# Causal attention with an FP4 feed-forward layer on eight cores: whole-unit DMA transposes, and the weights' rounding on VectorE

### Which function is being tuned?

```python
scores = einsum('bhtd,bhsd->bhts', q, k) * scale + bias      # 16 heads of 64, relative bias, T = 2048, C = 128
scores = where(causal, scores, -inf)
out = einsum('bhts,bhsd->bhtd', softmax(scores), v)
x = layernorm(x + out @ Wp + bp)

def fp4_linear(x, w):                                        # blocks of 16 along the last dimension
    return einsum('bsk,nk->bsn', fp4_quant_dequant(x), fp4_quant_dequant(w))

h = silu(fp4_linear(x, w_gate)) * fp4_linear(x, w_up)        # 128 -> 352
x = layernorm(x + fp4_linear(h, w_down))                     # 352 -> 128
```

### What does the change do?

The transposes of a unit are no longer sent in groups of at most eight tiles and for each part apart. A unit of up to eight tiles is turned by one transpose for both parts, a larger one by one transpose for each part: 48 in all. For this the two parts of a unit lie side by side in the rings, and a unit has a whole place in the turned ring, which is free again when its former unit is weighed. ScalarE and GpSimd still work in pieces of at most eight tiles. A place in the ring of rows is written again when both parts of its former unit are turned. The weights' rounding is done by VectorE alone, at steps 30 to 42, and no longer by VectorE and GpSimd at units 8 to 12.

```diff
@@ -59,9 +59,9 @@
 EXP_LAG, REC_LAG, VECTOR_LAG = 1, 5, 5
 SUM_LAG, SPREAD_LAG = 2, 1
 QUAD = 4
-HI_STEP, LO_STEP, GROUP = 4, 8, 8
+HI_STEP, LO_STEP, PIECE_TILES, JOINED = 4, 8, 8, 8
 FRING, RRING, TRING = 48, 48, 48
-TURNS = 12
+TURN_SEMS = 24
 LOW_VECTOR = []
 LN_TOP = 15 * math.log(2.0)
 
@@ -101,34 +101,37 @@
 TILE_AT = [sum(blocks_of(x) for x in range(u)) for u in range(NU + 1)]
 
 
-def groups_of(u):
+def pieces_of(u):
 
     n = blocks_of(u)
-    parts = -(-n // GROUP)
-    cuts = {n * k // parts for k in range(parts + 1)} | {k for k in range(1, n) if (TILE_AT[u] + k) % TRING == 0}
-    cuts = sorted(cuts)
+    parts = -(-n // PIECE_TILES)
+    cuts = [n * k // parts for k in range(parts + 1)]
     return [(u, a, b) for a, b in zip(cuts, cuts[1:])]
 
 
-GROUPS = [g for u in range(NU) for g in groups_of(u)]
-GROUP_NO = {g: n for n, g in enumerate(GROUPS)}
-
-
-def steps_of(group):
-
-    u, a, b = group
-    return [(u, part, list(range(c, min(c + size, b)))) for part, size in ((0, HI_STEP), (1, LO_STEP)) for c in range(a, b, size)]
-
-
-STEPS = [x for g in GROUPS for x in steps_of(g)]
+PIECES = [x for u in range(NU) for x in pieces_of(u)]
+PIECE_NO = {x: n for n, x in enumerate(PIECES)}
+
+
+def turns_of(u):
+
+    return [(u, 0, 2)] if blocks_of(u) <= JOINED else [(u, 0, 1), (u, 1, 2)]
+
+
+TURNS = [x for u in range(NU) for x in turns_of(u)]
+TURN_NO = {(u, part): n for n, (u, a, b) in enumerate(TURNS) for part in range(a, b)}
+
+
+def steps_of(u):
+
+    n = blocks_of(u)
+    return [(u, part, list(range(c, min(c + size, n)))) for part, size in ((0, HI_STEP), (1, LO_STEP)) for c in range(0, n, size)]
+
+
+STEPS = [x for u in range(NU) for x in steps_of(u)]
 FIRST_STEP = [next(n for n, x in enumerate(STEPS) if x[0] == u) for u in range(NU)]
 LAST_STEP = [max(n for n, x in enumerate(STEPS) if x[0] == u) for u in range(NU)]
 HALF_STEP = LAST_STEP[NU // 2 - 1]
-
-
-def steps_through(part, tile):
-
-    return 1 + max(k for k, (u, _, tiles) in enumerate(x for x in STEPS if x[1] == part) if TILE_AT[u] + tiles[0] <= tile)
 
 
 def place(room):
@@ -145,6 +148,7 @@
 
 F_AT, F_BEFORE = place(FRING)
 R_AT, R_BEFORE = place(RRING)
+T_AT, T_BEFORE = place(TRING)
 
 
 def low_owner(u):
@@ -152,7 +156,7 @@
     return 1 if u in LOW_VECTOR else 0
 
 
-LOWS = [sum(len(groups_of(x)) for x in range(u + 1) if low_owner(x) == low_owner(u)) for u in range(NU)]
+LOWS = [sum(len(pieces_of(x)) for x in range(u + 1) if low_owner(x) == low_owner(u)) for u in range(NU)]
 
 
 def events():
@@ -191,8 +195,7 @@
 G_HIGH_AT, G_LOW_AT = {1: [4], 3: [5], 7: [6], 9: [7]}, {2: [4], 4: [5], 8: [6], 12: [7]}
 WT_AT = {48: 0, 56: 1, 64: 2}
 
-W_VECTOR_AT = {8: 0, 10: 1, 20: 2}
-W_POOL_AT = {8: 0, 10: 1, 11: 2, 12: 3}
+W_VECTOR_AT = {30: 0, 33: 1, 36: 2, 39: 3, 42: 4}
 
 STAGES = [("attend", 5), ("stats_x", 1), ("root_x", 0), ("norm_x", 6), ("most_x", 1), ("scale_x", 0), ("magic_x", 0), ("round_x", 6),
           ("turn_x", 4), ("keep_x", 0), ("gate", 8), ("silu", 0), ("open", 6), ("up", 3), ("gated", 0), ("most_hid", 1),
@@ -248,8 +251,8 @@
         g16 = sb("g_parts", [P, 2, NT, H, QB], F16)
         wvp = sb("wv_wp", [P, H, C])
         probs = sb("probs", [P, FRING * P])
-        rows = sb("probs_rows", [P, 2, RRING * P], F16)
-        turned = sb("probs_turned", [P, 2, TRING, P], F16)
+        rows = sb("probs_rows", [P, 2 * RRING * P], F16)
+        turned = sb("probs_turned", [P, 2 * TRING, P], F16)
         spread = sb("recs_spread", [P, QUAD * P])
         cmax = sb("chunk_max", [P, 4, 6])
         umax = sb("unit_max", [P, 4])
@@ -289,10 +292,9 @@
             sem(n) for n in ("scores_ps", "scores_copied", "max_ready", "bias_ready", "exp_done", "rec_done"))
         hi_done, u_done, spread_ps, spread_rd = (sem(n) for n in ("hi_done", "u_done", "spread_ps", "spread_rd"))
         lo_done = [sem(f"lo_done_{n}") for n in ("pool", "vector")]
-        step_done = [sem(f"{part}_step_done") for part in ("hi", "lo")]
-        turned_in = [[sem(f"{part}_turned{n}") for n in range(TURNS)] for part in ("hi", "lo")]
-        w_inv, w_over, w_magic, w_steps, w_quant, wt_ps, wt_rd = (
-            sem(n) for n in ("w_inv_rd", "w_over_scale", "w_magic_rd", "w_steps", "w_quant", "wt_ps", "wt_rd"))
+        weighed = sem("unit_weighed")
+        turned_in = [sem(f"turned{n}") for n in range(TURN_SEMS)]
+        w_quant, wt_ps, wt_rd = (sem(n) for n in ("w_quant", "wt_ps", "wt_rd"))
         xb_ready = sem("xb_ready")
         att_ps, var_rd, std_rd, zn_rd = (sem(n) for n in ("att_ps", "var_rd", "std_rd", "zn_rd"))
         xa_rd, x_abs, ha_rd, h_abs = (sem(n) for n in ("xa_rd", "x_abs", "ha_rd", "h_abs"))
@@ -337,7 +339,8 @@
             return probs[:, P * F_AT[u] + a:P * F_AT[u] + a + w]
 
         def row_cols(u, part, a, w):
-            return rows[:, part, P * R_AT[u] + a:P * R_AT[u] + a + w]
+            at = P * (2 * R_AT[u] + part * blocks_of(u)) + a
+            return rows[:, at:at + w]
 
         def low_wait(engine, u):
 
@@ -389,45 +392,42 @@
             p = p_cols(u, 0, P * blocks_of(u))
             act.activation(p, p, ACT.Exp, bias=nbias[:, u:u + 1], scale=e_scale, accum_out=sums[:, u:u + 1]).then_inc(exp_done, 1)
 
-        def turned_wait(engine, part, n):
-
-            engine.wait_ge(turned_in[part][n % TURNS], 16 * (n // TURNS + 1))
+        def turned_wait(engine, u, part):
+
+            n = TURN_NO[u, part]
+            engine.wait_ge(turned_in[n % TURN_SEMS], 16 * (n // TURN_SEMS + 1))
 
         def unit_high(act, u):
 
             act.wait_ge(exp_done, u + 1)
             if R_BEFORE[u] is not None:
-                low_wait(act, R_BEFORE[u])
-                for group in groups_of(R_BEFORE[u]):
-                    turned_wait(act, 0, GROUP_NO[group])
-            for _, a, b in groups_of(u):
+                turned_wait(act, R_BEFORE[u], 0)
+                turned_wait(act, R_BEFORE[u], 1)
+            for _, a, b in pieces_of(u):
                 col, w = P * a, P * (b - a)
                 act.activation(row_cols(u, 0, col, w), p_cols(u, col, w), ACT.Copy).then_inc(hi_done, 1)
 
         def unit_low(engine, u):
 
-            if R_BEFORE[u] is not None:
-                for group in groups_of(R_BEFORE[u]):
-                    turned_wait(engine, 1, GROUP_NO[group])
-            for _, a, b in groups_of(u):
+            for _, a, b in pieces_of(u):
                 col, w = P * a, P * (b - a)
-                engine.wait_ge(hi_done, GROUP_NO[u, a, b] + 1)
+                engine.wait_ge(hi_done, PIECE_NO[u, a, b] + 1)
                 engine.tensor_tensor(row_cols(u, 1, col, w), p_cols(u, col, w), row_cols(u, 0, col, w),
                                      ALU.subtract).then_inc(lo_done[low_owner(u)], 1)
 
-        def turn_group(sp, group, part):
-
-            u, a, b = group
-            k = groups_of(u).index(group)
-            if part == 0:
-                sp.wait_ge(hi_done, GROUP_NO[group] + 1)
-            else:
-                sp.wait_ge(lo_done[low_owner(u)], LOWS[u] - len(groups_of(u)) + k + 1)
-            if TILE_AT[u] + b > TRING:
-                sp.wait_ge(step_done[part], steps_through(part, TILE_AT[u] + b - 1 - TRING))
-            at = (TILE_AT[u] + a) % TRING
-            sp.dma_start_transpose(turned[:, part, at:at + b - a, :],
-                                   row_cols(u, part, P * a, P * (b - a))).then_inc(turned_in[part][GROUP_NO[group] % TURNS], 16)
+        def turn_unit(sp, n):
+
+            u, first, last = TURNS[n]
+            if first == 0:
+                sp.wait_ge(hi_done, PIECE_NO[pieces_of(u)[-1]] + 1)
+                if T_BEFORE[u] is not None:
+                    sp.wait_ge(weighed, T_BEFORE[u] + 1)
+            if last == 2:
+                low_wait(sp, u)
+            blocks, parts = blocks_of(u), last - first
+            at = 2 * T_AT[u] + first * blocks
+            sp.dma_start_transpose(turned[:, at:at + parts * blocks, :],
+                                   row_cols(u, first, 0, P * parts * blocks)).then_inc(turned_in[n % TURN_SEMS], 16)
 
         def unit_reciprocal(v, u):
             v.wait_ge(exp_done, u + 1)
@@ -468,21 +467,22 @@
                     pe.wait_ge(u_done, b - 1)
                 else:
                     pe.wait_ge(g_low, 6 + b)
-            if (u, part, tiles[0]) in STARTS:
-                turned_wait(pe, part, STARTS[u, part, tiles[0]])
+            if tiles[0] == 0:
+                turned_wait(pe, u, part)
             at = P * place_of(u)
             out = u_bank[b % 2][:, at:at + P]
             for j in tiles:
-                moving = turned[:, part, (TILE_AT[u] + j) % TRING, :]
+                moving = turned[:, 2 * T_AT[u] + part * blocks_of(u) + j, :]
                 last = pe.matmul(out, xk16[:, 0, j, :], moving, start=part == j == 0, stop=part == 1 and j == blocks_of(u) - 1)
                 if part == 0:
                     last = pe.matmul(out, xk16[:, 1, j, :], moving, start=False, stop=False)
```

(54 more changed lines are left out.)

### What did one profiled run look like?

How to read it: one execution, slowest core, us unless ns; L and a number is a source line. 1 busy time by engine, 2 the same in 40 slices (tenths; PEclk the granted TensorE clock), 3 DMA queues, 4 the chain that set the end, 5 groups by cost and what they waited for, 6 DMA issues and landing times.

```text
span 200.8 us, 3835 instructions; the slowest of 8 cores (194.7 to 200.8 us)
## 1 busy us (share of the span) xinstructions
PE 170.7 (85%) x1390; PEld 127.5 (63%) x1390; DVE 107.0 (53%) x418; ACT 110.7 (55%) x170; POOL 96.6 (48%) x71
## 2 busy tenths in 40 slices
PE   7798924999999999985997999976999665979992
PEld 5567603667667667653775887753778454869671
DVE  5375993777776653163716443849457810023462
ACT  2133797489898676443658819292898310043321
POOL 1003956067797999992918721734566600000000
PEclk9999995788888888888888888885688856688886
DMA  5754998799658756369889888669859274900000
GB/s 114 180 171 111 181 205 169 143 160 186 120 104 86 131 115 116 71 118 133 145 159 133 155 164 131 108 115 129 151 111 129 52 142 85 137 9 13 3 0 13
DMA packets 81756, 23.58 MB, mean 117 GB/s; under 512 B 77591, under 2 KB 80712, under 8 KB 81736
## 3 DMA queue, kind: packets, MB, share of 16 engines
q1 hardware_dynamic: 81504, 23.23, 65.6%
q10 hardware_dynamic: 232, 0.10, 0.5%
HBM read 4.29 MB, written 0.14 MB: 22 GB/s over the span
## 4 chain that ended last, share of the span: by engine, by line
PE 34%; DMA 15%; POOL 14%; SPq 12%; ACT 9%; DVE 9%; issue 6%; POOLq 0%; ACTq 0%; DVEq 0%
DMA probs_turned<-probs_rows 11%; POOL probs_rows L415 9%; SPq L429 8%; PE summed L477 5%; PE summed L884 5%; PE scores L358 4%; PE scores L357 4%; PE scores L356 4%; DMA x_channels<-in_xt 3%; ACT probs L390 3%; PE summed L479 3%; ACT probs_rows L405 3%; PE scores L593 2%; PE feed_forward L494 2%; PE feed_forward L593 2%
## 5 line engine op out<-in xcount | busy, mean ns | idle before, releaser
L415 POOL TENSOR_TENSOR probs_rows<-probs,probs_rows 128x640 f16<-128x640 f32 (+7 forms) x52 | 74.8, 1464 | 43.1 <-ACT probs_rows L405 39.0
L477 PE MATMUL summed<-probs_turned,x_key_parts 128*128 128x128 f16 x544 | 68.6, 246 | 17.4 <-DMA probs_turned<-probs_rows 17.4
L477 PEld LDWEIGHTS summed<-probs_turned,x_key_parts 128*128 128x128 f16 x544 | 51.3, 112 | 34.1 <-issue 17.1
L373 DVE TENSOR_SCALAR_CACHE_REDUCE probs<-scores 128x512 f32<-128x512 f32 (+6 forms) x78 | 42.5, 555 | 24.7 <-PE scores L358 17.4
L390 ACT ACTIVATE probs<-probs,minus_max,scales 128x640 f32<-128x640 f32 (+15 forms) x32 | 41.2, 1289 | 23.1 <-DVE minus_max L385 23.1
L479 PE MATMUL summed<-probs_turned,x_key_parts 128*128 128x128 f16 x272 | 46.6, 248 | 0.0
L405 ACT ACTIVATE probs_rows<-probs 128x640 f16<-128x640 f32 (+7 forms) x52 | 37.4, 755 | 6.8 <-DMA probs_turned<-probs_rows 5.9
L479 PEld LDWEIGHTS summed<-probs_turned,x_key_parts 128*128 128x128 f16 x272 | 30.6, 113 | 5.6 <-issue 4.9
L356 PE MATMUL scores<-x_channel_parts,g_parts 128*128 128x512 f16 (+3 forms) x80 | 31.8, 401 | 2.5 <-DVE probs L373 1.5
L357 PE MATMUL scores<-x_channel_parts,g_parts 128*128 128x512 f16 (+3 forms) x80 | 32.1, 402 | 0.0
L358 PE MATMUL scores<-x_channel_parts,g_parts 128*128 128x512 f16 (+3 forms) x80 | 32.1, 402 | 0.0
(11 more groups left out here) (167 smaller groups left out, 198.9 us busy)
## 6 DMA issues: line engine op xcount, KB each, us to landing
probs_turned<-probs_rows SPq DMA_TRANSPOSE x104, 2.8
x_channels<-in_xt SPq DMA_DIRECT2D x4, 256.0 KB, 7.2
w_ffn<-in_wffn SPq DMA_DIRECT2D x1, 560.0 KB, 4.7
wq_t<-in_wqt SPq DMA_DIRECT2D x2, 256.0 KB, 3.9
pairs<-in_wkt SPq DMA_DIRECT2D x4, 128.0 KB, 4.5
wv_t<-in_wvt SPq DMA_DIRECT2D x1, 512.0 KB, 5.5
pairs<-in_wp SPq DMA_DIRECT2D x2, 256.0 KB, 6.7
band<-bias_lines SPq DMA_DIRECT2D x2, 72.0 KB
```

The lines of the kernel that those rows point to most:

```text
L373: last = v.tensor_scalar(dst, src, 1.0, -BIG, ALU.mult, ALU.max, accum_out=most)
L415: engine.tensor_tensor(row_cols(u, 1, col, w), p_cols(u, col, w), row_cols(u, 0, col, w), ALU.subtract).then_inc(lo_done[low_owner(u)], 1)
L477: last = pe.matmul(out, xk16[:, 0, j, :], moving, start=part == j == 0, stop=part == 1 and j == blocks_of(u) - 1)
```

### How long did it take before?

| what | before |
|---|---|
| median of 3 runs | 203.17 us |
| profiled execution, its own time | 202.62 us |
| its span (core 0, the slowest) | 200.8 us |
| spans of the other cores | 194.7 to 198.9 us |
| granted TensorE clock, cores 0 and 1 / cores 2 to 7 | 0.80 and 0.81 / 0.91 to 0.94 |
| busy: TensorE, VectorE, ScalarE, GpSimd | 170.7, 107.0, 110.7, 96.6 us |
| chain that ended last: transposes' transfer, their issue, GpSimd's low parts | 11.4%, 7.8%, 8.5% |
| transposes of probabilities | 104 |

### Did it help?

The edit saved 7.4% of the run time.

| | before | after |
|---|---|---|
| median | 202.74 us (4 runs) | 188.10 us (4 runs, 186.97 to 189.63) |
| ratio | | 0.926, 95% interval 0.917 to 0.934 |
| span of the profiled execution, slowest core (core 0 in both) | 200.8 us | 185.4 us |
| transposes of probabilities | 104 | 48 |

The kernel became 14.6 us faster.

What follows compares the result with a forecast made beforehand. The prediction took the kernel to be held by issuing transposes on SyncE's queue more than by their bytes. Tail 9 plus middle 5 less 2 for the later start made 12 us off 203: 191 us, between 183 and 202.

Steps and rivals of the forecast that it cites:

- the tail: Behind the last low half, the queue's issues shrink to TensorE's remaining weighing or to issue plus landing: about 9 us less.
- the middle: Ahead of the tail, GpSimd loses the weights' steps and SyncE's queue is free there too: 5 us gained.
- a later start: The first unit comes later, as whole units wait for all their pieces: 2 us charged, TensorE being full from then on.
- GpSimd's relief from the weights' steps: VectorE takes these steps, two of which took 4.0 and 2.5 us on the chain; counted within the 5 us.
- The issue, taken as independent of size: On SyncE's queue, transposes of seven tiles and of one or two cost the same, 1.24 us each.
- the 60 us of the forecast: On SyncE's queue, 48 transposes issued for 104 were to take about 60 us.
- The landing, forecast to grow to 5 us for 16 tiles: The landing of a transpose was to grow from 2.8 us to perhaps 5 for 16 tiles.
- The strongest way to the slower side: Issue or landing grows in proportion for 14 to 16 tiles, and 8 large units wait 1 us more each: 211 us.

### Why was the prediction right, and where its terms were not?

**The main cause.** The time was set by how many DMA transposes SyncE's queue had to issue, one after another at a median of 1.24 us each and 104 in all, and not by their bytes. The change sends 48. It counts where they stand: in the mean of the eight cores the last low float16 part of the probabilities, GpSimd's last step (the last low half), began 4.6 us earlier, at 150.7 us for 155.3, and behind it 2 or 3 transposes were still to be issued and not 11 to 14. With the new transposes alone and the weights' rounding left as it was, the kernel took 187.9 us, like the whole change (188.1 us; before 202.3 to 202.7). With the whole change but each turn cut into pieces, 96 issues of the same bytes under the same waits, it took 198.6 us. With more issues in the last eight units alone, 60 in all, it took 192.6 us, but with 64 issues, only 5 of them behind the last low half, 187.0 us. The DMA engines' time for the same 23.2 MB stayed where it was, 131.7 us before and 131.4 us after.

**The forecast of 191 us (183 to 202) held the measured 188.1 us.** Its sum was 9 us from the tail, 5 us from the middle, less 2 us for a later start, 12 us in all; measured were 14.6 us. In the means of the eight cores each term missed by about 1 us, all to the same side: the tail gave 10.1 us, the last low half came 4.6 us earlier although the first weighing came 1.1 us later, which makes the middle 5.7 us if the later start is passed on whole, and the start cost 1.1 us.

**The tail, forecast 9 us: right.** It was said that behind the last low half the queue goes on issuing for the end of the kernel, and that this would shrink to what is left to weigh, or to an issue and a landing. In the mean of the eight cores the time from the start of the last low half to that of the last weighing fell from 20.3 to 10.2 us. On core 0, the slowest in both profiled executions, it fell less, from 19.6 to 12.2 us; on cores 2, 4 and 6 by 12.4, 14.0 and 10.0 us. Of the two things it could shrink to it was issue and landing: on core 0 the landing of a transpose of 13 tiles, 6.8 us from the start of its issue, stands last in the chain there, with 4 us of TensorE's weighing and feed-forward steps behind it up to the last weighing. With only the last eight units cut into pieces again, 12 more issues, the kernel took 192.6 us (a ratio of 0.951 for 0.926, some 5 us given back); the last low half stayed where it was (150.3 us in the mean), the time behind it grew to 16.4 us, and its chain shows the issues in a row.

**The middle, forecast 5 us: the size right, the mechanism half wrong.** The queue alone moved the last low half forward, by 7.0 us on core 0 (158.1 to 151.1), by 3.2 to 6.4 us on cores 2, 4 and 6 and by 4.6 us in the mean of the eight. Before, ScalarE and GpSimd had on core 0 waited 5.9 and 4.2 us for transposes to free the ring of rows, and after the change neither did. With the first 24 units cut into pieces again (36 more issues) ScalarE waited again, 6.6 us on core 0, the last low half came at 155.1 us in the mean, as before the change, and the kernel took 191.0 us (a ratio of 0.948, some 4 us given back). But the forecast had counted GpSimd's relief from the weights' steps as a part of it, without saying how large a part, because two of them stood in the chain of waits with 4.0 and 2.5 us. That part was nothing. With only the weights moved the kernel took 202.9 us against 202.3, a ratio of 1.002 (0.998 to 1.006), and the last low half came at 155.8 us in the mean, no earlier than before. GpSimd's steps lay in the chain, but taking them away left TensorE waiting for transposes as long: 22.1 us in 21 waits before and 23.7 us in 25 with only the weights moved, both on core 5. With only the transposes changed the last low half began at 150.5 us in the mean, as early as with the whole change. That the 5 us came all the same is luck: the queue alone gave what it and GpSimd's relief were to give together.

**The start, charged 2 us: 1.1 us in the mean, and different on every core.** The first weighing began 0.4 us later on core 0 (32.7 to 33.1), 1.9 and 3.8 us later on cores 2 and 4, and 1.2 us earlier on core 6. With the parts of small units not joined, so that the high half needn't wait for the low, the first weighing came 0.8 us earlier and the last low half 1.7 us earlier than with the whole change; but 5 issues were then left behind it and not 2 or 3, the last stretch was 2.4 us longer, and the kernel took 187.0 us, the same as the whole change.

**The issue, taken as independent of size: wrong for the large ones.** In the tail before it held from one tile to seven (1.18 and 1.25 us, but one of 1.95). Over all cores the median issue is 1.28 us for 8 tiles before the change, and after it 1.43 us for 12 and 2.18 us for 16. So the 48 issues take 85 us of core 0's queue and not the 60 us of the forecast, and the 104 issues before took 137 us and not 129: some are much longer than the median. The queue became 52 us lighter and not 69. This cost nothing that can be seen, as the 85 us lie in a stretch of 126 us (29.1 to 154.7), with room. The landing, forecast to grow to 5 us for 16 tiles, has a median of 4.5 us for 16 tiles, but the one on which the tail ends took 6.8 us for 13. The strongest way to the slower side had issue and landing grow in proportion for 14 to 16 tiles and the kernel end at 211 us. From 8 tiles before to 16 after, the issue grew 1.7 times, nearly so, but the landing only from 3.4 to 4.5 us, and most issues are of fewer tiles: the queue won 52 us all the same.

The Trainium skill's page "DMA: Bandwidth & Descriptors", under "Rules for kernel authors", advises to coalesce many small transfers into one large one. The direction agrees here; what was saved is the time of the issuing queue, as the unchanged 131 us of the DMA engines show.

### What carries over to other kernels?

Add up the durations of a queue's issues: when the sum nears the stretch in which they go out (here 137 of 150 us), fewer and larger transfers gain, even if the DMA engines have room and their bytes stay. Then look at how many issues are left when the last input is ready, for the end waits for all of these: 60 issues with 9 left took 192.6 us, 64 with 5 left 187.0 us and 48 with 2 or 3 left 188.1 us. Merging the small transfers further, from 64 to 48, bought nothing. To find which stretch a gain comes from, undo the change in one stretch at a time and compare the mean of all cores, as the cores of one execution differ by up to 6 us here. An engine's steps in the chain of waits are worth their length only if nothing else, ready at the same time, would hold the same wait; moving them alone is the test, and here it gave nothing.

### What was not expected of the hardware?

A lower clock of TensorE did not set the time before. In the profiled execution of before, cores 0 and 1 were granted 0.80 and 0.81 of full speed and the other six 0.91 to 0.94:

```profile
core 0: 200.8 us, clock 0.804
core 1: 198.8 us, clock 0.806
...
core 4: 198.5 us, clock 0.919
...
core 6: 198.9 us, clock 0.919
```

The spans differ by 2 us between cores whose clocks differ by an eighth. That fits TensorE waiting for transposes: core 2, at 0.918, waited for them in its weighing 24.1 us, and core 0, at 0.804, 17.4 us. Other runs of the same kernel agree: 17 of them, with every core at 0.89 or more, took 200.8 to 203.6 us, and the profiled one with its two cores at a low clock 202.6 us. Core 0 alone took 197.0 to 201.8 us, with a median of 199.5, in 20 runs in which it was granted 0.89 to 0.93, and 200.8 us at 0.804. So a higher clock is worth some 1.3 us of core 0's gain of 15.4 us by this comparison, and cores 2 to 7, whose clock hardly moved (0.91 to 0.94 before, 0.91 to 0.96 after), went from 194.7 to 198.9 us to 181.8 to 184.3 us.
